# Repeated router weights of the second mixture: two 768 KB transfers per part, in two parts, in place of two 384 KB transfers in four parts

## The chip, the core and the metric

The kernel runs on one core of one Trainium2 chip. The metric is the device time of one execution in microseconds. Of the kernel before there are three timed runs and one profiled execution, with the trace that the rows below come from.

## The reference, cut to what matters

The model is a small fused network over 4 sequences of 4128 tokens with 64 features: an embedding stage, attention, a first mixture of experts, a retention stage and a second mixture of experts. The change touches the second mixture alone:

```python
def _L1_ffn_ref(x, Wg, bg, bias, W1, b1, W2, b2):
    x_flat = x.reshape(-1, D_MODEL)                       # 16512 tokens x 64
    gate_logits = x_flat @ Wg + bg + bias                 # 8 experts
    topk_vals, topk_idx = jax.lax.top_k(gate_logits, TOP_K)   # 2 of 8
    topk_w = jax.nn.softmax(topk_vals, axis=-1)
    combine = (jax.nn.one_hot(topk_idx, NUM_EXPERTS, dtype=x.dtype) * topk_w[..., None]).sum(axis=1)
    h = jax.nn.relu(jnp.einsum('td,edh->teh', x_flat, W1) + b1)
    y = jnp.einsum('teh,ehd->ted', h, W2) + b2
    out = jnp.einsum('ted,te->td', y, combine)
    return out.reshape(x.shape)
...
    h = h + _L1_ffn_ref(_layernorm(h, axis=-1), L1_ffn_Wg, L1_ffn_bg, L1_ffn_bias, L1_ffn_W1, L1_ffn_b1, L1_ffn_W2, L1_ffn_b2)
```

The router's weight of an expert is not negative, so it can be multiplied into the token ahead of the expert's first product. The kernel does that.

## The kernel before, in words

The tokens are worked on in 11 groups (`NG`). A group holds 3 token tiles of 128 for each of the 4 sequences, 1536 tokens in all. With features on partitions, two sequences lie side by side on the lower and the upper 64 partitions (`h` is 0 or 1) and a second index `c` picks the pair, so a group is two arrays of 128 x 384.

In the second mixture (`mix2_pe`, `mix2_v`, `mix2_s`, and `weights_spread` on SyncE) a group has 16 units on TensorE: `u = 8 c + e` for pair `c` and expert `e`. `hidden` (L587) multiplies the scaled tokens `zc` by an expert's first matrix, ScalarE applies the ReLU (L1230), and `outputs` (L596) multiplies by the second matrix. TensorE works on units by twos, and the `outputs` of two units come one step behind their `hidden`.

The scaled tokens are made by VectorE in `scale(g, par, q)` (L994), `q` from 0 to 7, two experts each: the normalised tokens `ztm` plus 1.0, times the router weights `cS`. The kernel keeps six 384-column places of `zc`, and `scale` runs two steps ahead of TensorE: the scales 0 and 1 of the next group stand at the end of a group's program on VectorE.

`cS` holds the router weights of a group, repeated over the 64 feature partitions: 128 partitions x 2 pairs x 8 experts x 384 tokens, 3 MB, in one copy only. It is filled through DRAM. When ScalarE has evacuated the small transposed weights `cT` of a group (L1171), SyncE writes them to DRAM (L1436, 48 KB), waits for that, and then reads them back with a broadcast over 64 partitions (L1443). In the kernel before this is done in four parts. A part is one pair `c` and one half of the experts, and has two DMAs, one for each half of the partitions, of 64 rows x 6144 bytes. A part has its own semaphore (`xcs_in0` to `xcs_in3`), and scales 0, 2, 4 and 6 wait for one each. Since `cS` has one copy, SyncE holds a part of the next group back until the two scales that read its old contents are done (`xzc_ready`). All transfers of SyncE stand in one queue, in the order of the program. Behind the fills of groups 6 and 10 the same queue has stores of the output.

The second mixture begins with `first_pe` and `first_s`: the router of group 0 is computed, its weights go through DRAM like the others, and only then TensorE can begin on `hidden`.

Of the kernel before, what the change touches and what calls it, by code (L numbers as in the profile page):

```python
# [40 lines left out]
TW = TG * P  # L41
# [8 lines left out]
def steps(eng, step):  # L50

    for g in range(NG):
        step(g, g % 2, g + 1 if g + 1 < NG else None, g + 2 if g + 2 < NG else None)


def late(g, n):

    return not isinstance(g, int) or g >= n


def build(nc, a, out, wd_dram, cb_dram):
    with ExitStack() as ctx:
        top = ctx

        def sb(name, shape, dt=F32, where=None):
            return (where or ctx).enter_context(nc.sbuf_tensor(name, shape, dt))

        def sem(name):
            return ctx.enter_context(nc.semaphore(name))
# [24 lines left out]
        def S(name):  # L94
            if name not in sems:
                sems[name] = sem(name)
            return sems[name]
# [20 lines left out]
        with embed:  # L118
# [14 lines left out]
                g=[P, D], b=[P, D], wT=[D, D], ob=[P, D], z=[P, D], zT=[D, P], o=[P, D], q=[P, D]).items()}  # L133
# [28 lines left out]
        cS = sb("cS", [P, 2, E, TW])  # L162
# [254 lines left out]
        def moe_sum_v(v, ph, g, par):  # L417

            link = chain(v, ph + "sum_v", g, 1)
            link(v.tensor_reduce(three(ln_sum[:, par]), grp(g), X, ALU.add))  # L420
            v.tensor_scalar(ln_mean[:, par], ln_sum[:, par], 1.0 / D, None, ALU.mult).then_inc(S(ph + "mean_ready"), 1)  # L421
# [455 lines left out]
        def top_two(v, ph, g):  # L877

            link = chain(v, ph + "top_v", g, 11)
            v.wait_ge(S(ph + "lg_ready"), g + 1)  # L880
            src = ps[:, bank[ph], 0:GT * E].rearrange("p (j e) -> p j e", e=E)
            if ph == "x":
                ins = v.tensor_tensor(R(0), src, row(lgb[:, 0:E]), ALU.add)
            else:
                ins = v.tensor_copy(R(0), src)
            ins.then_inc(S(ph + "lg_used"), 1)
            v.wait_ge(S(ph + "lg_used"), g + 1)
            cur = 0
            for n in range(2):
                link(v.tensor_reduce(rt[:, n, :], R(cur), X, ALU.max))  # L890
                yield
                link(v.tensor_tensor(R(1), R(cur), bce(rt[:, n, :]), ALU.is_equal))
                yield
                link(v.tensor_tensor(R(1), R(1), row(desc[:, :]), ALU.mult))
                yield
                link(v.tensor_reduce(rt[:, 2, :], R(1), X, ALU.max))
                yield
                link(v.tensor_tensor(R(2 + n), R(1), bce(rt[:, 2, :]), ALU.is_equal))
                yield
                if n == 0:  # L900
                    link(v.scalar_tensor_tensor(lg[:, 4, :], lg[:, 2, :], -1e30, lg[:, 0, :], ALU.mult, ALU.add))
                    cur = 4
                    yield
            v.tensor_tensor(rt[:, 3, :], rt[:, 0, :], rt[:, 1, :], ALU.subtract).then_inc(S(ph + "gap_ready"), 1)
            yield

        def weights(v, ph, g):

            link = chain(v, ph + "wgt_v", g, 4 if ph == "m" else 2)
            v.wait_ge(S(ph + "tanh_ready"), g + 1)  # L910
            v.tensor_scalar(rt[:, 6, :], rt[:, 4, :], -0.5, 0.5, ALU.mult, ALU.add)
            link(v.tensor_scalar(rt[:, 5, :], rt[:, 4, :], 0.5, 0.5, ALU.mult, ALU.add))
            v.tensor_tensor(R(2), R(2), bce(rt[:, 5, :]), ALU.mult)
            link(v.tensor_tensor(R(3), R(3), bce(rt[:, 6, :]), ALU.mult))
            yield
            if ph == "x":
                if late(g, 1):
                    v.wait_ge(S("xct_mm"), g)
                v.tensor_tensor(comb[:, :], lg[:, 2, :], lg[:, 3, :], ALU.add).then_inc(S("xcomb_ready"), 1)
                yield  # L920
                return
            link(v.tensor_tensor(comb[:, :], lg[:, 2, :], lg[:, 3, :], ALU.add))
            cj = comb[:, :].rearrange("p (j e) -> p j e", e=E).unsqueeze(2).to_broadcast([P, GT, 2, E])
            cs = combS[:, :, :].rearrange("p j (r x e) -> p j r x e", r=2, x=2)
            if late(g, 1):
                v.wait_ge(S(ph + "ct_mm"), g)
            link(v.tensor_scalar(cs[:, :, :, 0, :], cj, 1.0, None, ALU.mult))
            v.tensor_tensor(cs[:, :, :, 1, :], cj, cs[:, :, :, 0, :].bitcast(F32), ALU.subtract).then_inc(S(ph + "comb_ready"), 1)
            yield

        def add_chunk(v, ph, g, c):

            v.wait_ge(S(ph + "y_back"), 2 * g + c + 1)
            if ph == "m":
                v.wait_ge(S("mhz_added"), g + 1)
            dst = grp(g).rearrange("p (h c) t d -> p c h t d", c=2)[:, c]
            v.tensor_tensor(dst, dst, ps[:, 7, 0:TW].rearrange("p (t h d) -> p h t d", t=TG, h=2), ALU.add).then_inc(S(ph + "h_added"), 1)
# [46 lines left out]
        def mix2_v(v):  # L984
            U = 16

            def scale(g, par, q):

                if q % 2 == 0:
                    v.wait_ge(S("xcs_in%d" % (q // 2)), 32 * (g + 1))  # L990
                if 8 * g + q >= 3:
                    v.wait_ge(S("xh_mm"), U * g + 2 * q - 4)
                e, k = 2 * (q % 4), 2 * ((8 * g + q) % 3)
                v.scalar_tensor_tensor(zc[:, k:k + 2, :], ztm[:, par, q // 4, :].unsqueeze(1).to_broadcast([P, 2, TW]), 1.0, cS[:, q // 4, e:e + 2, :], ALU.add, ALU.mult).then_inc(S("xzc_ready"), 1)  # L994

            def step(g, par, ahead, far):
                top = top_two(v, "x", ahead) if ahead is not None else None
                wgt = weights(v, "x", ahead) if ahead is not None else None
                for k in range(U // 2):
                    if k + 2 < 8:  # L1000
                        scale(g, par, k + 2)
                    elif ahead is not None:
                        scale(ahead, 1 - par, k - 6)
                    if top is not None:
                        for _ in range((0, 6, 9)[k] if k < 3 else 0):
                            next(top, None)
                    if k == 2 and wgt is not None:
                        next(wgt)
                        next(wgt)
                    if k == 3 and far is not None:  # L1010
                        moe_sum_v(v, "x", far, par)
                    if k == 3 and late(g, 1):
                        add_chunk(v, "x", g - 1, 1)
                    if k == 5 and far is not None:
                        moe_var_v(v, "x", far, par)
                    if k == 6:
                        add_chunk(v, "x", g, 0)

            v.wait_ge(S("ret_added"), NT)
            for _ in top_two(v, "x", 0):  # L1020
                pass
            for _ in weights(v, "x", 0):
                pass
            v.wait_ge(S("xzt_ready"), 2)
            scale(0, 0, 0)
            scale(0, 0, 1)
            steps(v, step)
            add_chunk(v, "x", NG - 1, 1)
# [312 lines left out]
        def _(sp):  # L1341
# [54 lines left out]
            n = S("deepw_in")  # L1396
# [34 lines left out]
            def weights_spread(g):  # L1431

                if g >= 2:
                    sp.wait_ge(S("xcs_in3"), 32 * (g - 1))
                sp.wait_ge(S("xct_ready"), g + 1)
                sp.dma_start(cb_dram[g % 2].rearrange("b (e n) -> (b e) n", e=E), cT[:, g % 2, :]).then_inc(S("xct_put"), 16)  # L1436
                sp.wait_ge(S("xct_put"), 16 * (g + 1))
                for q in range(4):
                    c, e = q // 2, 4 * (q % 2)
                    if g >= 1:  # L1440
                        sp.wait_ge(S("xzc_ready"), 8 * (g - 1) + 2 * q + 2)
                    for h in range(2):
                        sp.dma_start(cS[64 * h:64 * h + 64, c, e:e + 4, :].rearrange("p e n -> p (e n)"),  # L1443
                                     cb_dram[g % 2, 2 * h + c, e * TW:(e + 4) * TW].partition_broadcast(64)).then_inc(S("xcs_in%d" % q), 16)

            def store_out(g0, g1):

# [6 lines left out]
            for g in range(NG):  # L1454
                weights_spread(g)
                if g == 6:
                    store_out(0, 4)
                if g == 10:
                    store_out(4, 8)
# [314 lines left out]
```

## Time and profile before

| | us |
|---|---|
| median of three runs | 1191.82 (1190.05 to 1194.76) |
| the profiled execution | 1190.87 |
| its span, first to last instruction | 1189.1 |
| TensorE busy in the span | 1056.7 (89%) |
| VectorE busy | 718.8 (60%) |
| ScalarE busy | 433.9 (36%) |

The profiled execution has 1.77 us outside of its span. The second mixture takes the last 335 us, from about 854 us on. Idle time of an engine is put down to what released it; on SyncE only the issue of a DMA is seen, and its time to landing stands apart.

### The profile page before, as it was taken

The numbers are of one execution on the slowest core, as the hardware profiler recorded it, in microseconds if no ns is written. First come the engines' busy times: TensorE is split into PE (matmuls) and PEld (weight loads), VectorE is DVE, ScalarE is ACT, GpSimd is POOL, SyncE is SP. The second block draws the span as 40 slices with busy tenths as digits, with TensorE's granted clock in tenths as the row PEclk, the third lists the DMA queues.
The fourth block names the chain that finished last, engine by engine and source line by source line (L and its number), as shares of the span: only waits on it lengthen the run. The fifth ranks groups of instructions, "written<-read, shape, count | busy, mean of one in ns | idle before, by whom it ended". The sixth has DMA issues, their size and how long they took to land.

```text
span 1189.1 us, 15216 instructions
## 1 busy us (share of the span) xinstructions
PE 1056.7 (89%) x5807; PEld 588.6 (49%) x5807; DVE 718.8 (60%) x1313; ACT 433.9 (36%) x640; POOL 250.7 (21%) x172
## 2 busy tenths in 40 slices
PE   2699957699999869999998899998499999999997
PEld 0234445477777634444443677776344444444442
DVE  1899689634444474666667588887355555555541
ACT  1010045233333334454444233222055555555543
POOL 1000034134444430000001244444211111111100
PEclk9799989799999978999999799999599999999999
DMA  8865030000000000000000000000165555574453
GB/s 182 196 152 120 0 84 1 1 2 1 1 1 2 27 0 1 1 1 1 1 1 1 14 28 28 28 28 1 44 138 114 116 112 117 115 164 109 109 131 68
DMA packets 41976, 66.49 MB, mean 56 GB/s; under 512 B 30608, under 2 KB 32624, under 8 KB 40112
## 3 DMA queue, kind: packets, MB, share of 16 engines
q1 hardware_dynamic: 41408, 64.86, 24.5%
q8 instruction: 47, 0.77, 0.3%
q10 hardware_dynamic: 432, 0.59, 0.2%
q14 instruction: 25, 0.20, 0.1%
q0 software_dynamic: 64, 0.07, 0.0%
HBM read 60.11 MB, written 5.36 MB: 55 GB/s over the span
## 4 chain that ended last, share of the span: by engine, by line
PE 70%; DVE 18%; issue 3%; POOL 3%; ACT 3%; DMA 2%; ACTq 0%; SPq 0%; DVEq 0%; POOLq 0%
PE ps L587 11%; PE ps L596 11%; PE ps L315 9%; PE ps L1506 7%; PE ps L516 5%; PE ps L535 5%; PE ps L326 3%; PE ps L468 3%; PE ps L301 3%; PE ps L526 2%; POOL rot L1319 2%; PE ps L459 2%; DVE rA L1041 2%; DVE ln_var L364 2%; PE ps L485 2%
## 5 line engine op out<-in xcount | busy, mean ns | idle before, releaser
L1230 ACT ACTIVATE hc<-ps 128x768 f32<-128x768 f32 x176 | 133.1, 808 | 141.9 <-PE ps L587 141.9
L408 POOL TENSOR_TENSOR ln_rs<-ln_ve,nhalf 128x12 f32<-128x12 f32 x44 | 100.8, 2290 | 346.5 <-DVE ln_ve L365 237.0
L994 DVE SCALAR_TENSOR_TENSOR zc<-ztm,cS 128x768 f32<-128x768 f32 x88 | 92.5, 1053 | 98.2 <-DMA cS<-router_weights 59.2
L587 PE MATMUL ps<-zc,gw1x 64*128 64x384 f32 x704 | 138.7, 513 | 9.4 <-DVE zc L994 9.4
L596 PE MATMUL ps<-hc,gw 128*64 128x384 f32 x704 | 132.7, 499 | 0.0
L948 DVE TENSOR_TENSOR hc<-hact,ps 128x768 f32<-128x768 f32 x88 | 83.9, 953 | 69.6 <-PE ps L526 51.1
L1197 ACT ACTIVATE hact<-ps,fb 128x768 f32<-128x768 f32 x88 | 79.3, 901 | 81.0 <-PE ps L516 80.9
L1506 PE MATMUL ps<-ring,ident 128*128 128x512 f32 x224 | 99.9, 608 | 4.7 <-DVE ring L1602 2.5
L819 DVE TENSOR_TENSOR zs<-sig,ps 128x768 f32<-128x768 f32 x44 | 42.0, 954 | 97.2 <-PE ps L315 97.2
L587 PEld LDWEIGHTS ps<-zc,gw1x 64*128 64x128 f32 x704 | 61.1, 187 | 67.6 <-issue 24.0
L433 POOL TENSOR_TENSOR lnbuf<-hid,ln_mean 128x768 f32<-128x768 f32 x22 | 33.0, 1502 | 230.5 <-DVE ln_mean L421 230.5
L596 PEld LDWEIGHTS ps<-hc,gw 128*64 128x64 f32 x704 | 42.8, 136 | 75.9 <-issue 55.5
L516 PE MATMUL ps<-ztm,fw 64*128 64x384 f32 x352 | 78.8, 526 | 0.0
L535 PE MATMUL ps<-hc,fw 128*64 128x384 f32 x352 | 77.1, 519 | 0.0
L1506 PEld LDWEIGHTS ps<-ring,ident 128*128 128x128 f32 x224 | 43.4, 195 | 60.7 <-issue 53.8
L1319 POOL TENSOR_TENSOR rot<-rA,rB 128x512 f32<-128x512 f32 x33 | 47.8, 1447 | 105.4 <-DVE rB L1042 105.4
L315 PE MATMUL ps<-ztH,wmH 128*128 128x384 f32 x176 | 64.7, 368 | 5.4 <-DVE wmL L811 5.4
L1602 DVE TENSOR_TENSOR ring<-rows,wdyn 128x2048 f32<-128x2048 f32 x28 | 62.6, 2284 | 1.2 <-PE ps L1506 1.1
L1133 ACT ACTIVATE sig<-ps,bgc 128x768 f32<-128x768 f32 x44 | 39.8, 904 | 62.5 <-PE ps L301 59.7
L315 PE MATMUL ps<-ztL,wmH 128*128 128x384 f32 x176 | 60.4, 343 | 0.0
L315 PE MATMUL ps<-ztH,wmL 128*128 128x384 f32 x176 | 60.2, 342 | 0.0
L404 ACT ACTIVATE lnbuf<-lnbuf 128x768 f32<-128x768 f32 x44 | 37.0, 842 | 45.7 <-DVE lnbuf L358 30.7
(220 smaller groups left out, 1694.6 us busy)
## 6 DMA issues: line engine op xcount, KB each, us to landing
cS<-router_weights SPq DMA_DIRECT2D x88, 384.0 KB, 8.7
rows<-in_x_rows_dram SPq DMA_DIRECT2D x24, 528.0 KB, 11.7
tabc<-in_tables_dram SPq DMA_DIRECT2D x11, 384.0 KB, 3.0
out_dram<-hid SPq DMA_DIRECT2D x8, 384.0 KB, 11.2
xch<-in_x_dram SPq DMA_DIRECT2D x2, 1024.0 KB, 10.0
lnbuf<-in_x_dram SPq DMA_DIRECT2D x2, 1024.0 KB, 22.1
wdyn<-dynamic_weights SPq DMA_DIRECT2D x8, 144.0 KB, 3.2
out_dram<-hid SPq DMA_DIRECT2D x4, 256.0 KB, 3.7
```

Of the source, the lines that this page charges most:

```text
L315: mm = pe.matmul(ps[:, 2 + 2 * (k % 2) + h, 0:TW], w[:, 2 * i + h, pair, P * mc:P * mc + P], z[:, g, pair, :], start=(n == 0), stop=(n == 5))
L408: p.tensor_tensor(ln_rs[:, par], ln_ve[:, par], nhalf[:, :], ALU.pow).then_inc(S(ph + "rs_ready"), 1)
L516: mm = pe.matmul(ps[:, 2 * (u % 2) + h, 0:TW], fw1[half[h], P * e:P * e + P], ztm[half[h], par, c, :], start=True, stop=True)
L535: mm = pe.matmul(ps[half[h], 6, 0:TW], fw2[:, e, :], hc[:, u % 4, h, :], start=False, stop=(e == 3), skip_group_check=True)
L587: mm = pe.matmul(ps[:, 2 * (u % 2) + h, 0:TW], gw1x[half[h], P * e:P * e + P], zc[half[h], k, :], start=True, stop=True)
L596: mm = pe.matmul(ps[half[h], 6, 0:TW], gw2[:, e, :], hc[:, u % 4, h, :], start=False, stop=(e == 7), skip_group_check=True)
L948: v.tensor_tensor(hc[:, u % 4], hact[:, u % 4], ps[:, 4:6, 0:TW], ALU.mult).then_inc(S("mhc_ready"), 1)
L994: v.scalar_tensor_tensor(zc[:, k:k + 2, :], ztm[:, par, q // 4, :].unsqueeze(1).to_broadcast([P, 2, TW]), 1.0, cS[:, q // 4, e:e + 2, :], ...
L1197: s.activation(hact[:, u % 4], ps[:, b:b + 2, 0:TW], ACT.Gelu, bias=fb1[:, e:e + 1]).then_inc(S("mh_act"), 1)
L1230: s.activation(hc[:, u % 4], ps[:, b:b + 2, 0:TW], ACT.Relu).then_inc(S("xh_act"), 1)
L1319: p.tensor_tensor(rot[:, t, :, :, :], rA[:, :, :, :], rB[:, :, :, :], ALU.add).then_inc(S("rot_ready"), 1)
L1506: mm = pe.matmul(ps[:, base + q, :], ident[:, :], ring[:, k % RING, 8 * q:8 * q + 8, :], start=(n == 0), stop=(n == NTERM - 1))
```

## The change

The two DMAs of a part become twice as long: a part is now a whole pair `c` with all 8 experts, 64 rows x 12288 bytes in each DMA, 768 KB. There are two parts with one semaphore each, 4 DMAs a group in place of 8, and 44 in place of 88 in all. VectorE waits ahead of scales 0 and 4, no longer ahead of 2 and 6. SyncE waits for scale 3 of the group before ahead of the first part, and for scale 7 ahead of the second. The bytes, the DRAM buffer and all other work stay.

```diff
             def scale(g, par, q):
 
-                if q % 2 == 0:
-                    v.wait_ge(S("xcs_in%d" % (q // 2)), 32 * (g + 1))
+                if q % 4 == 0:
+                    v.wait_ge(S("xcs_in%d" % (q // 4)), 32 * (g + 1))
                 if 8 * g + q >= 3:
                     v.wait_ge(S("xh_mm"), U * g + 2 * q - 4)
...
             def weights_spread(g):
 
                 if g >= 2:
-                    sp.wait_ge(S("xcs_in3"), 32 * (g - 1))
+                    sp.wait_ge(S("xcs_in1"), 32 * (g - 1))
                 sp.wait_ge(S("xct_ready"), g + 1)
                 sp.dma_start(cb_dram[g % 2].rearrange("b (e n) -> (b e) n", e=E), cT[:, g % 2, :]).then_inc(S("xct_put"), 16)
                 sp.wait_ge(S("xct_put"), 16 * (g + 1))
-                for q in range(4):
-                    c, e = q // 2, 4 * (q % 2)
+                for c in range(2):
                     if g >= 1:
-                        sp.wait_ge(S("xzc_ready"), 8 * (g - 1) + 2 * q + 2)
+                        sp.wait_ge(S("xzc_ready"), 8 * (g - 1) + 4 * c + 4)
                     for h in range(2):
-                        sp.dma_start(cS[64 * h:64 * h + 64, c, e:e + 4, :].rearrange("p e n -> p (e n)"),
-                                     cb_dram[g % 2, 2 * h + c, e * TW:(e + 4) * TW].partition_broadcast(64)).then_inc(S("xcs_in%d" % q), 16)
+                        sp.dma_start(cS[64 * h:64 * h + 64, c, :, :].rearrange("p e n -> p (e n)"),
+                                     cb_dram[g % 2, 2 * h + c, :].partition_broadcast(64)).then_inc(S("xcs_in%d" % c), 16)
```

On SyncE the fill of one group (here group 2) stands like this in the kernel before; `router_weights` is the DRAM buffer `cb_dram`, and `xcs_in`, `xzc_ready`, `xct_put` are the semaphores named above:

```order
L1436 DMA router_weights<-cT 32x384 [waits xct_ready,xcs_in3]
L1443 DMA cS<-router_weights 64x1536 [waits xzc_ready,xct_put]
L1443 DMA cS<-router_weights 64x1536
L1443 DMA cS<-router_weights 64x1536 [waits xzc_ready]
L1443 DMA cS<-router_weights 64x1536
L1443 DMA cS<-router_weights 64x1536 [waits xzc_ready]
L1443 DMA cS<-router_weights 64x1536
L1443 DMA cS<-router_weights 64x1536 [waits xzc_ready]
L1443 DMA cS<-router_weights 64x1536
```

After the change the same place reads:

```order
L1436 DMA router_weights<-cT 32x384 [waits xct_ready,xcs_in1]
L1442 DMA cS<-router_weights 64x3072 [waits xzc_ready,xct_put]
L1442 DMA cS<-router_weights 64x3072
L1442 DMA cS<-router_weights 64x3072 [waits xzc_ready]
L1442 DMA cS<-router_weights 64x3072
```

No other instruction moves on any engine; what moves is the bytes that stand ahead of each semaphore.

## Rows read from the trace of the kernel before

**Rows 1.** Stretch: us, busy us of PE, PEld, DVE, ACT, POOL, clock, DMA share, GB/s.
```profile
875.00:904.00 29.00, 29.00 (x162) 12.63 (x158) 14.40 (x34) 15.54 (x25) 5.86 (x3) 1.00 0.50 111
```

**Rows 2.** Waits from 850 us on: who, for what, us in total, times, longest.
```profile
DVE zc L994 <- DMA cS<-router_weights: 59.2, 19, 9.2
...
PE ps L587 <- DVE zc L994: 9.4, 1, 9.4
```

**Rows 3.** Timeline, group 0: start us, us, engine line op xcount [idle before, releaser].
```profile
855.55 4.94 SPq L1443 DMA_DIRECT2D cS<-router_weights  x8
861.65 1.83 DVE L994 SCALAR_TENSOR_TENSOR zc<-ztm,cS 128x768 f32<-128x768 f32 x2 [9.21 <-DMA cS<-router_weights]
862.76 2.93 PE L587 MATMUL ps<-zc,gw1x 64*128 64x384 f32 x8 [9.37 <-DVE zc L994]
...
865.41 0.96 DVE L994 SCALAR_TENSOR_TENSOR zc<-ztm,cS 128x768 f32<-128x768 f32 x1 [1.93 <-DMA cS<-router_weights]
```

**Rows 4.** Timeline: the fill of group 5, with group 4's scale 7 at 996.33.
```profile
995.38 0.31 SPq L1436 DMA_DIRECT2D router_weights<-cT  x1
...
996.33 0.96 DVE L994 SCALAR_TENSOR_TENSOR zc<-ztm,cS 128x768 f32<-128x768 f32 x1 [0.45 <-PE ps L587]
...
996.93 4.92 SPq L1443 DMA_DIRECT2D cS<-router_weights  x8
...
1002.74 1.10 DVE L994 SCALAR_TENSOR_TENSOR zc<-ztm,cS 128x768 f32<-128x768 f32 x1 [3.62 <-DMA cS<-router_weights]
...
1007.76 0.59 PE L587 MATMUL ps<-zc,gw1x 64*128 64x384 f32 x2
```

**Rows 5.** Timeline of TensorE: first matmuls of unit 0, groups 1 and 10.
```profile
892.11 0.59 PE L587 MATMUL ps<-zc,gw1x 64*128 64x384 f32 x2
...
1152.33 0.59 PE L587 MATMUL ps<-zc,gw1x 64*128 64x384 f32 x2
```

**Rows 6.** Timeline of VectorE: scale 2 of groups 1, 2, 4, 6, 7, 9, 10.
```profile
891.35 0.96 DVE L994 SCALAR_TENSOR_TENSOR zc<-ztm,cS 128x768 f32<-128x768 f32 x1 [1.27 <-DMA cS<-router_weights]
...
919.94 0.96 DVE L994 SCALAR_TENSOR_TENSOR zc<-ztm,cS 128x768 f32<-128x768 f32 x1 [1.44 <-DMA cS<-router_weights]
...
978.66 0.96 DVE L994 SCALAR_TENSOR_TENSOR zc<-ztm,cS 128x768 f32<-128x768 f32 x1 [2.30 <-DMA cS<-router_weights]
...
1035.71 0.96 DVE L994 SCALAR_TENSOR_TENSOR zc<-ztm,cS 128x768 f32<-128x768 f32 x1 [1.64 <-DMA cS<-router_weights]
...
1065.52 0.96 DVE L994 SCALAR_TENSOR_TENSOR zc<-ztm,cS 128x768 f32<-128x768 f32 x1 [2.48 <-DMA cS<-router_weights]
...
1122.24 0.96 DVE L994 SCALAR_TENSOR_TENSOR zc<-ztm,cS 128x768 f32<-128x768 f32 x1 [1.21 <-DMA cS<-router_weights]
...
1151.54 0.96 DVE L994 SCALAR_TENSOR_TENSOR zc<-ztm,cS 128x768 f32<-128x768 f32 x1 [1.82 <-DMA cS<-router_weights]
```

**Rows 7.** Fill of group 5: issue ns, first and last issue, issue to landing.
```profile
L1443 SPq DMA_DIRECT2D cS<-router_weights x8: 445/594/603, 996.9 to 1001.2; - x8
...
DMA to landing us min/median/max: 3.9/8.2/12.0
```

**Rows 8.** The same view of six queued 528 KB loads, rows of 8448 bytes.
```profile
L1345 SPq DMA_DIRECT2D rows<-in_x_rows_dram x6: 493/597/607, 88.3 to 91.4; - x6
...
DMA to landing us min/median/max: 5.3/10.0/14.6
```

**Rows 9.** The same view of two queued 1024 KB loads, rows of 16384 bytes.
```profile
L1349 SPq DMA_DIRECT2D lnbuf<-in_x_dram x2: 596/596/597, 40.2 to 40.8; - x2
...
DMA to landing us min/median/max: 20.2/22.1/24.0
```

**Rows 10.** Timeline of VectorE: scale 4 of group 5.
```profile
1016.73 0.96 DVE L994 SCALAR_TENSOR_TENSOR zc<-ztm,cS 128x768 f32<-128x768 f32 x1
```

**Rows 11.** Stretches as in Rows 1: the retention stage, and TensorE's start in group 0.
```profile
700.00:730.00 30.00, 27.53 (x222) 22.61 (x223) 25.63 (x59) 9.26 (x18) 12.32 (x9) 1.00 0.09 28
...
862.00:866.00 4.00, 3.24 (x10) 1.65 (x11) 2.07 (x3) 1.09 (x2) 0.00 (x0) 0.50 1.02 223
```

## The prediction

> **What bounds the kernel now.** I read the busy time by stretch first, then the waits of the second mixture, then the timeline of two groups. In the steady stretch TensorE is busy 29.00 of 29.00 us at the full clock [rows 1], and the first unit of a group starts every 28.91 us: 892.11 in group 1, 1152.33 in group 10, (1152.33 - 892.11) / 9 [rows 5]. The bound of the stage is TensorE's own work, and nothing later in a group can win back a delay put into it.
>
> The waits show who is near that bound. VectorE waits 59.2 us in 19 places for the transfers into `cS`, but TensorE waits for VectorE's scaled tokens once only, 9.4 us, at the start [rows 2]. So in the ten later groups the transfers' lateness is covered, and in group 0 it is paid in full. The question is how much cover there is.
>
> In group 5 the write of the small weights is issued at 995.38, the first fill at 996.93 (1.55 later), and TensorE starts unit 0 at 1007.76, 12.38 after the write [rows 4]. Both ends hang on TensorE's own program, so this distance stands in every group. From a scale's start to TensorE's first matmul on it pass 862.76 - 861.65 = 1.11 us [rows 3]. So whatever scale 0 waits for has 12.38 - 1.55 - 1.11 = 9.72 us from the first issue to its landing. Today it waits for two transfers of 384 KB and starts at 1002.74, 5.81 after the first issue, with 3.9 us to spare [rows 4].
>
> **The transfers.** The eight fills of group 5 land 3.9 us after the first issue at 996.9, the last 12.0 after 1001.2 [rows 7], so they follow one another by (1013.2 - 1000.8) / 7 = 1.77 us each, though issued 0.6 apart: the queue is full, and bytes decide. Loads of 528 KB follow by (106.0 - 93.6) / 5 = 2.48 us [rows 8], loads of 1024 KB by (64.8 - 60.4) = 4.4 us [rows 9].
>
> **The change, part by part.** (1) The wait of scale 0. It now covers what the first four transfers covered, 1536 KB. When the fourth lands today can be seen from scale 2, which waits for it: its start is the landing, or a later bound of it. This gives the time by the same bytes in the same queue.
>
> Group 0: scale 2 starts at 865.41, scale 0 at 861.65 [rows 3]. Scale 0 moves to where scale 2 is: +3.76 us, and TensorE, which was waiting for it, with it. From then on everything in the group stands behind TensorE. All of it is paid.
>
> Groups 1 to 10: TensorE would like to start unit 0 at 892.11 + 28.913 (g - 1). It could start 1.11 after the landing. From [rows 6]: group 1, 891.35 + 1.11 - 892.11 = 0.35 late; group 2, 0.03; group 4, 0.92; group 6, 0.14; group 7, 1.04; group 10, 0.32; group 9 is 0.07 early. In the same view of groups 3, 5 and 8 scale 2 starts 0.14 us or more ahead of the edge (I count 0.15, 0.14, 0.14). Sum of the late ones: 2.80 us. TensorE has no idle time, so this too is paid: the cover of 3.9 us is used up almost exactly.
>
> Queued behind the waiting scale 0 on VectorE are the addition of the group's first half (L937), scales 1, 2 and 3, then the router. TensorE uses one scale every 28.91 / 8 = 3.6 us on the mean, VectorE makes one in 0.96 us [rows 6], and the addition between them has half the columns. So VectorE catches up behind the landing as fast as TensorE asks, and the router waits for TensorE's logits as before. These cost nothing.
>
> (2) The waits of scales 2 and 6 go. Scale 2 was not on TensorE's path; it now stands behind scale 1 instead. Nothing gained.
>
> (3) The second part. Scale 4 waits for the whole second pair, which is all landed at 1001.2 + 12.0 = 1013.2; scale 4 starts at 1016.73 for reasons of the router ahead of it [rows 7, 10]. 3.5 us of cover, cost nothing.
>
> (4) SyncE. The second part's wait moves from scale 5 to scale 7 of the group before. Scale 7 ends at 996.33 + 0.96 = 997.29 [rows 4]; the third issue would stand at about 998.1, two issues after 996.93. Even if held back some us, it would only stand behind the first pair's bytes. Behind it are the stores and the next group's write, both of which wait for later things. The first part waits for scale 3, long done. Four issues of 0.6 us each go, from a sequencer that nobody waits for. Nothing.
>
> (5) Size. That four transfers become two of twice the size may shift the landing by some s. No 768 KB transfer is in the trace, so I bound it. By the rate of the 528 KB loads a pair takes 2 x 768 / 528 x 2.48 = 7.22 us, by that of the 1024 KB ones 2 x 768 / 1024 x 4.4 = 6.60, against 4 x 1.77 = 7.08 today: -0.48 to +0.14. The first landing less one transfer's time is 3.9 - 1.77 = 2.1 us at 384 KB and 5.3 - 2.48 = 2.8 us at 528 KB [rows 7, 8]: 0 to +0.7. Together s is between -0.48 and +0.84. I take +0.2: rows of 12288 bytes are nearest in length to the 8448 of the 528 KB loads for the rate, while the source and the target are those of the 384 KB ones, which speaks for little added at the start.
>
> s moves group 0 and every group that is late, or becomes so. At +0.2: 3.76 + 0.2 = 3.96, and the late groups 0.55 + 0.23 + 0.05 + 1.12 + 0.06 + 0.34 + 1.24 + 0.06 + 0.13 + 0.52 = 4.30.
>
> **Sum**, against the profiled execution's 1190.87: 3.96 + 4.30 = 8.26, so 1199.1 us. That execution is 0.95 below the median of the three runs, 1191.82, and their scatter is 4.7 us; I leave the forecast on the profile's own footing. About 0.5%, 6.0 us, is what a measurement of this kernel can tell from no change. The sum passes that at s = -0.1 (3.66 + 2.27).
>
> **The rivals.**
>
> The cover holds (not slower). Each queued transfer may carry a cost of its own, and half of them go. The rows: 4.4 us at 1024 KB and 1.77 at 384 KB leave 1.77 - 384 x (4.4 - 1.77) / 640 = 0.19 us apiece, and the rate bound gives s = -0.48. Then group 0 pays 3.28, and of the others only groups 4 (0.44) and 7 (0.56) are late: 4.3, so 1195.2 us. It decides from s below -0.1, that is, if the second transfer lands within 9.6 us of the first issue in most groups. For it: the two 1024 KB loads. Against: the six 528 KB loads, whose rate is that of the fills. The Trainium skill, SBUF — State Buffer, section "The DMA setup-cost knee", goes further: each DMA pays about 2 us whatever its size, so one should coalesce. By its fit (2 us + bytes / 436 GB/s) two transfers would take 7.6 us and four 11.6, an estimate by which no steady group would be late and the kernel would end near 1192.7. The trace doesn't bear this out: 1.77 us from landing to landing is less than that fixed part alone.
>
> Stalls cost the clock. After its long wait in group 0 TensorE runs at 0.50 of its clock, 1.2 GHz, from 862 to 866, and the eight matmuls of unit 0 and 1 take 2.93 us [rows 3, 11]. If each of ten stalls cost half of such a stretch, 2 us, the sum would be 8.3 + 20 = 28, so 1219 us. Against: in the retention stage TensorE idles 2.5 of 30 us, and the clock stands at 1.00 [rows 11]; my stalls are about 1.2 us or less in 28.9.
>
> The change doesn't do what it says, or helps: that needs the pair to land in 5.8 us, as the two smaller ones do. No row of a transfer to 64 partitions shows twice the rate. It would give 1190.9, and only scatter could call that faster.
>
> **How the numbers follow.** Forecast (late groups and group 0, over 6.0 us): 0.61, 1199.1 us. Cover holds: 0.31, 1195.2. Clock: 0.05, 1219. No effect: 0.03, 1190.9. The range goes from 1194.0, the second case less a us of scatter, to 1204.6, where s is +0.7, the whole start-up difference of [rows 8] (4.46 + 9.30 = 13.8). Slower by over 0.5%: 0.61 + 0.05 = 0.66; within: 0.31; faster: 0.03, the last case and scatter together.
>
> **What would show it.** In group 0 the start of scale 0 some 10 us after the first issue (now 6.1) and TensorE's one wait at about 13.3 us in place of 9.4. New rows of TensorE waiting for `zc` (L994), in some groups and not in all, 0.1 to 1.3 us each, most in groups 4 and 7. Waits of VectorE for `cS` at scale 0 of 7 to 8 us a group, and none at scales 2 and 4. The period of a group between 28.9 and 30.2 us. I am wrong if TensorE's waits after group 0 are absent (cover holds) or above 1.5 us in every group (transfers of that size are slower than any here), or if scale 4 waits for its transfer.

## The result, and the profile after

| | before | after |
|---|---|---|
| median, us (7 runs each) | 1191.82 (1188.19 to 1197.67) | 1200.18 (1197.50 to 1202.07) |
| the profiled execution | 1190.87 | 1197.50 |
| its span | 1189.1 | 1195.7 |
| from the write of group 0's small weights to the end | 335.13 | 343.81 |

The ratio is 1.0067, 95% interval 1.0051 to 1.0083: about 8.0 us slower. The forecast was 1199.1.

The last row of the table is the one to read, because the work ahead of the second mixture has nothing to do with the change. In the profile of after it happened to be 2.14 us shorter (the write is issued at 851.85, before at 853.99), and so the spans differ by 6.6 us only. The stage itself grew by 8.68 us.

The waits of after from 850 us on (who, for what, us in total, times, longest) answer to [rows 2]:

```profile
DVE zc L994 <- DMA cS<-router_weights: 98.8, 12, 13.0
...
PE ps L587 <- DVE zc L994: 17.4, 7, 13.2
```

TensorE waited once before, for 9.4 us. Now it waits 13.2 us once and 4.2 us in six other places. VectorE's waits became fewer and longer: 13.0 in group 0, one of 3.8 at scale 4 of group 10, and (98.8 - 13.0 - 3.8) / 10 = 8.2 on the mean at scale 0 of the ten later groups, a little over the 7 to 8 that were forecast.

The timeline of group 0 (start us, us, engine line op xcount [idle before, releaser]) answers to [rows 3]:

```profile
851.85 0.33 SPq L1436 DMA_DIRECT2D router_weights<-cT  x1
...
853.41 2.44 SPq L1442 DMA_DIRECT2D cS<-router_weights  x4
...
863.30 2.69 DVE L994 SCALAR_TENSOR_TENSOR zc<-ztm,cS 128x768 f32<-128x768 f32 x3 [12.99 <-DMA cS<-router_weights]
...
864.40 2.93 PE L587 MATMUL ps<-zc,gw1x 64*128 64x384 f32 x8 [13.15 <-DVE zc L994]
```

Scale 0 starts 863.30 - 853.41 = 9.89 us after the first issue, before 861.65 - 855.55 = 6.10. The scales 0, 1 and 2 now stand in one row without a gap: all their data came together.

Group 4 is the worst of the steady groups, in the same columns:

```profile
969.36 0.31 SPq L1436 DMA_DIRECT2D router_weights<-cT  x1
...
970.91 2.36 SPq L1442 DMA_DIRECT2D cS<-router_weights  x4
...
982.19 0.96 DVE L994 SCALAR_TENSOR_TENSOR zc<-ztm,cS 128x768 f32<-128x768 f32 x1 [9.09 <-DMA cS<-router_weights]
983.30 0.92 PE L587 MATMUL ps<-zc,gw1x 64*128 64x384 f32 x4 [1.48 <-DVE zc L994]
```

From the write to unit 0 it took 983.30 - 969.36 = 13.94 us, where the cover of [rows 4] has 12.38: 1.56 us late. The stretches of group 1 and of group 4 (columns of [rows 1]) show what a late group costs TensorE, and that the clock stays at 1.00 all the same:

```profile
875.00:904.00 29.00, 28.34 (x158) 12.48 (x156) 13.76 (x32) 15.16 (x23) 5.85 (x3) 1.00 0.51 111
962.00:991.00 29.00, 27.52 (x153) 12.41 (x153) 14.14 (x28) 15.16 (x23) 5.21 (x3) 1.00 0.51 111
```

The fill of group 5 answers to [rows 7]; this is the on-time case:

```profile
L1442 SPq DMA_DIRECT2D cS<-router_weights x4: 444/588/617, 1001.4 to 1003.1; - x4
...
DMA to landing us min/median/max: 5.9/10.7/15.2
```

The first transfer lands at 1001.4 + 5.9, the last at 1003.1 + 15.2, so they follow one another by 11.0 / 3 = 3.7 us, a little over twice the 1.77 of half the size.

By the same measure as for group 4, the lateness of groups 1 to 10 is 0.72, 0.10, 0.40, 1.56, 0, 0.31, 1.42, 0, 0.07 and 0.30 us, 4.88 in all. Group 0 takes 12.56 us from its write to unit 0 in place of 8.77: 3.79. The sum, 3.79 + 4.88 = 8.67, is the 8.68 of the stage.

### The profile page after: what moved, and what is told of

Same layout as the page of the kernel before. It is cut to its first block, busy times and chain, and to the rows that moved or that the text cites. A ratio compares the mean times of both kernels' runs of the same rounds, so it can differ in the third digit from the quotient of the medians.

```text
span 1195.7 us, 15151 instructions
## 1 busy us (share of the span) xinstructions
PE 1056.0 (88%) x5807; PEld 589.4 (49%) x5807; DVE 716.7 (60%) x1313; ACT 433.6 (36%) x640; POOL 250.7 (21%) x172
## 4 chain that ended last, share of the span: by engine, by line
PE 63%; DVE 19%; DMA 8%; issue 3%; ACT 3%; POOL 3%; SPq 0%; ACTq 0%; DVEq 0%; POOLq 0%
PE ps L315 9%; PE ps L587 8%; PE ps L596 8%; PE ps L1505 7%; DMA cS<-router_weights 6%; PE ps L516 5%; PE ps L535 5%; PE ps L326 3%; PE ps L468 3%; PE ps L301 3%; PE ps L526 2%; POOL rot L1319 2%; DVE rA L1041 2%; PE ps L459 2%; DVE ln_var L364 2%
## 5 line engine op out<-in xcount | busy, mean ns | idle before, releaser
L994 DVE SCALAR_TENSOR_TENSOR zc<-ztm,cS 128x768 f32<-128x768 f32 x88 | 90.4, 1048 | 111.6 <-DMA cS<-router_weights 98.8
L948 DVE TENSOR_TENSOR hc<-hact,ps 128x768 f32<-128x768 f32 x88 | 83.9, 953 | 66.7 <-PE ps L526 48.4
```

Of the source, the lines that this page charges most:

```text
L948: v.tensor_tensor(hc[:, u % 4], hact[:, u % 4], ps[:, 4:6, 0:TW], ALU.mult).then_inc(S("mhc_ready"), 1)
```

## The experiments

In all of them "late" means the time from a group's write to its unit 0 beyond the on-time value, summed over groups 1 to 10. Line numbers shift by a few in some kernels: L996 and L998 are the scale, L994 before.

**The two halves of the sum, apart.** One kernel keeps the four small parts in group 0 and uses the two large ones after it; the other does the reverse. `n` is the number of parts:

```diff
+                n = 4 if g == 0 else 2      # e1; in e2: 2 if g == 0 else 4
+                for q in range(n):
+                    w = 16 // n
+                    c, e = q * w // 8, q * w % 8
```

> The changed kernel, but group 0 is filled in four parts of 384 KB transfers as before; groups 1 to 10 in two parts of 768 KB. Measure: the second mixture from the write of group 0's small weights to the last instruction, 335.1 us before and 343.8 after. Theory (cover: group 0 pays its longer first wait of 3.8 us, and groups 1 to 10 pay where the second transfer of a pair lands later than 9.7 us after the first issue, 4.9 us in sum): 340.0 us, TensorE's wait in group 0 back at 9.4 us, and 4 to 5 us of waits for zc in the later groups. Rival (all of the loss comes from the start, the later waits are given back by TensorE): 335 to 336.

> The kernel before, but group 0 is filled in two parts of 768 KB transfers; groups 1 to 10 in four parts as before. Cover theory: 335.1 + 3.8 = 338.9 us for the second mixture, one wait of TensorE for zc, of 13.2 us, and none later. Rival (the larger transfers disturb what comes behind them, or the clock returns later): above 340, or waits in later groups too.

With group 0 fine (e1) the ratio is 1.0040 (1.0025 to 1.0055); with group 0 coarse (e2) it is 1.0029 (1.0017 to 1.0040). Together 0.69%, against 0.67% for the whole change. TensorE's waits for scaled tokens, of the first and of the second kernel:

```profile
PE ps L587 <- DVE zc L996: 13.2, 5, 9.6
```

```profile
PE ps L587 <- DVE zc L996: 13.0, 1, 13.0
```

The first has the old wait of 9.6 and 3.6 us in four others (late: 4.1 us); the second has the long wait and none after it (late: 0). So both halves of the sum are there, about equal, and they add. The stage of e2's profile is longer than before's by 5.44 us though, of which its start explains 3.65; the rest, 1.8 us, is a clock that came back later (last section).

**Small transfers with the wide waits.** Eight transfers of 384 KB as before, but two semaphores, each waited for at 64 a group:

```diff
-                if q % 2 == 0:
-                    v.wait_ge(S("xcs_in%d" % (q // 2)), 32 * (g + 1))
+                if q % 4 == 0:
+                    v.wait_ge(S("xcs_in%d" % (q // 4)), 64 * (g + 1))
```

> The changed kernel's two waits and two semaphores, but with the eight transfers of 384 KB of the kernel before. Cover theory (bytes ahead of the wait decide, their cutting little): fourth transfer lands where it did before, group 0 pays 3.8, the later groups 2.8 us and about 0.1 us of restart each time: 335.1 + 7.2 = 342.3 us, 1.5 below the changed kernel, which is what the doubled size costs. Rival (the size of the transfers is what costs): 335 to 337. Rival (each queued transfer carries a cost of its own): above 343.8.

The ratio is 1.0054 (1.0037 to 1.0070), and the waits are of the same kind as in after:

```profile
PE ps L587 <- DVE zc L994: 15.2, 4, 13.2
```

Group 0 takes 12.64 us from write to unit 0, as much as with the large transfers. The late groups give 2.3 us in place of 4.88; but this sum also differs between kernels that fill groups 1 to 10 alike (4.1 in e1, 2.8 in e11 below), so the 2.6 us between them can't be put down to the size. The loss therefore comes from how many bytes stand ahead of the semaphore, and hardly from the size of the transfers that carry them. The difference between the two ratios lies inside their intervals. For the size term I took the fourth landing, or the pair's, after the first issue, in groups 1 to 10 of all thirteen profiles: 80 groups with small transfers have a mean of 9.80 us and a median of 9.71, 50 groups with large ones 9.94 and 9.77. The size costs 0.06 to 0.14 us, which with a standard error of 0.08 is hardly told from nothing; a gain it is not.

**More cover.** In after, the transposition that yields the small weights is moved ahead of the `outputs` of its step on TensorE:

```diff
+                    if v == 3 and ahead is not None:
+                        turn_comb(pe, "x", ahead)
                     for u in (2 * v - 2, 2 * v - 1):
...
-                    if v == 3 and ahead is not None:
-                        turn_comb(pe, "x", ahead)
```

> The changed kernel with one thing moved: TensorE transposes the small weights (L478) of the next group ahead of the outputs of the same step and not behind them, 1.4 us earlier; ScalarE evacuates them behind the activation it is at, so the write is issued about 1.0 us earlier and the cover grows from 9.7 to about 10.7 us. Cover theory: only the groups that were late by more than 1.0 us (4 and 7) stay late, 1.0 us in sum, group 0 as changed: 335.1 + 3.8 + 1.0 = 339.9 us. Rival (the later waits come from the transfers themselves or TensorE's restart, not from cover): 343 to 344 as the changed kernel.

The time from write to unit 0 rises from 12.38 to 13.51 us, 1.13 more cover, and the late groups vanish but for 0.35 us in group 1:

```profile
PE ps L587 <- DVE zc L994: 13.5, 2, 13.2
```

The ratio falls to 1.0033 (1.0015 to 1.0051), that of e2, where group 0 alone pays. So the steady loss is a matter of about 1 us of cover. Group 0 has none, and its 12.60 us stand.

**Less cover.** Before (e4) and after (e5) with the same transposition, and its evacuation, one step later:

```diff
-                    if v == 3 and ahead is not None:
+                    if v == 4 and ahead is not None:
                         turn_comb(pe, "x", ahead)
...
-                    if k == 4 and ahead is not None:
+                    if k == 5 and ahead is not None:
                         evac_comb(s, "x", ahead, 1 - par)
```

> The kernel before (four parts of 384 KB transfers) with the write of the small weights later: TensorE transposes them (L478) one step later, ScalarE evacuates them one step later, so the write is issued about 3.5 us later and the cover, 9.7 us from the first issue to the landing that scale 0 waits for, falls to about 6.2. Cover theory: scale 0 starts 5.8 to 6.5 us after the first issue in the kernel before, so only a group near 6.5 is late: 0 to 1 us in sum, 335 to 336 us from group 0's write to the end. Rival (the place of the write in TensorE's program costs by itself): several us.

> The changed kernel (two parts of 768 KB transfers) with the same later write, cover about 6.2 us. Cover theory: the pair lands about 10.2 us after the first issue, so each of ten groups is 4.0 us late: 335.1 + 3.8 + 40 = 379 us from group 0's write to the end, and waits of TensorE for zc of about 3.9 us in each group. Rival (a stall costs the clock): the period of a group grows by more than its stall, clock below 1.00 in those stretches, above 390. Rival (TensorE's order absorbs part of a stall): below 365.

The cover fell by 2.93 us (12.38 to 9.45). Before bears that: ratio 1.0007 (0.9992 to 1.0022), late 1.1 us in two groups. Its spare of 3.9 us [rows 4] was real. After doesn't: 1.0412 (1.0379 to 1.0444), and every group waits. TensorE's waits in e4 and in e5:

```profile
PE ps L587 <- DVE zc L994: 10.5, 3, 9.5
```

```profile
PE ps L587 <- DVE zc L994: 44.5, 11, 13.3
```

That is 32.0 us of lateness, but the stage grew by 48.4 us over before's. Group 0's longer start is 3.9 of it; the remaining 12.5 us are TensorE's clock, in group 0 and after six of the ten later stalls. The stretch of e5 behind the stall of group 1, and of group 3:

```profile
902.00:906.00 4.00, 4.00 (x17) 1.34 (x13) 2.05 (x3) 1.99 (x3) 0.00 (x0) 0.57 0.94 197
967.00:971.00 4.00, 4.00 (x17) 1.35 (x13) 2.06 (x3) 2.11 (x3) 0.00 (x0) 0.57 0.94 197
```

TensorE is busy throughout, at a granted clock of 0.57 on the mean: most of the stretch at 1.2 GHz. The stalls ahead of a loss were 2.73, 2.75, 2.83, 2.92, 3.88 and 4.57 us; after 2.71, 2.89, 2.94 and 3.00 us it kept the clock. The rival by which stalls cost the clock has the right mechanism, then, but the stalls in after's later groups, 1.48 us at most, did not cost the clock.

**A smaller first wait.** If the bytes ahead of group 0's semaphore decide, fewer of them must help. The first part of group 0 becomes two pairs of 192 KB, and scale 1 waits for the second pair:

```diff
+                if g == 0 and q == 1:
+                    v.wait_ge(S("wd_in0"), 96)
...
-                    for h in range(2):
+                    for f in range(2 if g == 0 and q == 0 else 1):
+                        n = 2 if g == 0 and q == 0 else 4
+                        for h in range(2):
```

> The kernel before with group 0's first part cut the other way, into two transfers pairs of 192 KB for scale 0 and scale 1; all else as before. Cover theory (bytes ahead of the first wait): scale 0 of group 0 starts 1.8 us sooner, 4.3 us after the first issue in place of 6.1, TensorE's first wait 7.6 in place of 9.4 us, and nothing else changes: 333.3 us, 1.8 below the kernel before, apart from when the clock returns in group 0. Rival (a queued transfer has a cost of its own): no gain.

The first wait is 7.7 us, against 9.4 before and 13.2 after:

```profile
PE ps L587 <- DVE zc L996: 7.7, 1, 7.7
```

Write to unit 0 takes 7.07 us in place of 8.77, and the ratio is 0.9985 (0.9968 to 1.0002): 1.8 us less, which is the size of the gain but not separate from nothing. In the profiled execution the clock came back 16.4 us after unit 0, and group 0 lasted 35.03 us, so this profile speaks for the wait and not for the kernel's time.

**Two queues for the first fill.** Group 0's DMAs for the upper partitions are issued by ScalarE instead of SyncE, beside the others:

```diff
             first_s(s, "x")
+            s.wait_ge(S("xct_put"), 16)
+            for q in range(4):
+                c, e = q // 2, 4 * (q % 2)
+                s.dma_start(cS[64:128, c, e:e + 4, :].rearrange("p e n -> p (e n)"),
+                            cb_dram[0, 2 + c, e * TW:(e + 4) * TW].partition_broadcast(64)).then_inc(S("xcs_in%d" % q), 16)
```

> The kernel before, with group 0's transfers to the upper 64 partitions issued from ScalarE's queue, beside those to the lower 64 on SyncE's. If one queue in order is what keeps the transfers at 384 KB in 1.77 us, and the two halves of the partitions can be filled side by side, scale 0 starts about 4.3 us after the first issue in place of 6.1 (gain 1.8 us). If the sixteen engines are shared alike, 6 us as before, or worse, since both first parts then stand beside half of the second ones.

Group 0 on its two queues:

```profile
856.26 2.44 SPq L1448 DMA_DIRECT2D cS<-router_weights  x4
856.26 2.67 ACTq L1255 DMA_DIRECT2D cS<-router_weights  x4
...
862.59 1.83 DVE L994 SCALAR_TENSOR_TENSOR zc<-ztm,cS 128x768 f32<-128x768 f32 x2 [9.44 <-DMA cS<-router_weights]
```

Both issue at 856.26, and the landings take turns: 4.46 us (SyncE), 6.24 (ScalarE), 8.32 (SyncE), 10.67 (ScalarE) after it. Scale 0 starts 6.33 us after the first issue, 6.10 before. Ratio 1.0000 (0.9987 to 1.0013). The bytes of one stretch of time decide here too, not the queue: a second queue brought no gain. The Trainium skill, DMA: Bandwidth & Descriptors, section "Rules for kernel authors", says that two transfers to the two partition halves serialize. The landings agree: 4.46 and 6.24 us for the two halves of the first part, 1.78 apart.

**TensorE kept busy in the first wait.** To set the clock apart from the wait, matmuls whose results nobody reads are added behind `first_pe`: 8 in e7's kernel (e9), 10 in before (e10), 14 in after (e11):

```diff
             first_pe(pe, "x")
+            for n in range(8):
+                pe.matmul(ps[:, 7, 0:TW], ident[:, :], ztm[:, 0, n % 2, :], start=True, stop=True, skip_group_check=True)
```

> e7_first_half_size (group 0's first part in pairs of 192 KB) with eight matmuls of 128 x 384 added on TensorE, whose results nobody reads, in its wait for the first scaled tokens of the second mixture. Theory: in group 0 TensorE starts at 0.50 of its clock, and when the clock comes back differs from run to run (3.3 to 16.4 us after the first unit in the profiles so far, the period of group 0 29.2 to 35.0 us); busy through the wait, it starts at 1.00, unit 0 and 1 take 1.56 in place of 2.93 us, and the period of group 0 is about 27.7 us. First wait's end 1.8 us sooner than in the kernel before: 335.1 - 1.8 - 1.7 = 331.6 us from group 0's write to the end, ratio 0.995. Rival (the clock doesn't return for such work): as e7, 333 to 339.

> The kernel before with ten such matmuls in that wait. Theory: clock 1.00 at unit 0, 335.1 - 1.7 = 333.4 us, less scatter between runs; ratio 0.997. If the clock is not what scatters group 0, as before: 335 to 338.

> The changed kernel with fourteen such matmuls in that wait, which is 3.8 us longer. With the clock's return taken out of both, the change is seen alone against e10: 3.8 us in group 0 and the late groups' 4 to 5, 8.3 us, 341.7 us from group 0's write to the end, ratio to the kernel before 1.004. Rival (a longer idle stretch of TensorE costs clock as well, and is part of the change's price): the distance of the two is 4 to 6 us.

Group 0 of e9, with the added matmuls in the first row, and the stretch that begins there:

```profile
854.72 6.67 PE L630 MATMUL ps<-ztm,ident 128*128 128x384 f32 x16
...
861.68 0.96 DVE L998 SCALAR_TENSOR_TENSOR zc<-ztm,cS 128x768 f32<-128x768 f32 x1 [7.70 <-DMA cS<-router_weights]
...
862.79 1.56 PE L587 MATMUL ps<-zc,gw1x 64*128 64x384 f32 x8 [1.40 <-DVE zc L998]
```

```profile
862.00:866.00 4.00, 2.35 (x14) 1.40 (x14) 1.60 (x2) 1.90 (x3) 0.00 (x0) 1.00 1.02 229
```

The clock is 1.00 from unit 0 on, and the first eight matmuls take 1.56 us, not the 2.93 of [rows 3]. Ratios: e9 0.9964 (0.9951 to 0.9977), e10 0.9981 (0.9971 to 0.9991). In both profiles group 0 lasts 27.93 us, against 29.35 in before's. e9 has a median of 1187.42 us beside the 1191.20 of before, and is faster than before and after. In e11 the added matmuls ended 2.25 us ahead of unit 0, and the clock fell at 864.0, just behind it:

```profile
863.00:867.00 4.00, 3.26 (x11) 1.48 (x11) 3.02 (x4) 1.85 (x3) 0.00 (x0) 0.63 1.01 212
```

Its ratio is 1.0068 (1.0056 to 1.0080), like after's own. So it doesn't tell what the change costs at a kept clock; the number of matmuls was too small for that. Its late groups sum to 2.8 us, where after has 4.88 and e1 4.1, though all three fill groups 1 to 10 alike.

## Why the prediction came true, point by point

*Step 1, group 0.* 3.96 us were forecast, 3.79 measured. Moving scale 0 to where scale 2 stood was the whole of it (9.89 us after the first issue; 865.41 - 855.55 = 9.86 from [rows 3]). Shown by e2 and, from the other side, by e7.

*Step 1, the late groups.* 4.30 us were forecast, 4.88 measured, with groups 4 and 7 the latest, as forecast (1.12 and 1.24, measured 1.56 and 1.42). Shown by e1, and by e6, where 1.13 us of cover take it away. The mechanism is shown; that one profile came within 0.6 us of the forecast is in part luck, since the three profiles with these fills (after, e1, e11) have 4.88, 4.1 and 2.8, 3.9 on the mean. Two periods, 30.47 and 30.33 us, lie just above the 30.2 that I named. In the profiles before and after, a packet of an instruction load (on queue q8, which the profile lists as "instruction", apart from the kernel's data) lies inside group 4's fill; the DMA queues of after in that fill (queue, kind: packets, MB, share of 16 engines):

```profile
q1 hardware_dynamic: 222, 2.33, 88.3%
q8 instruction: 1, 0.02, 0.7%
```

Group 7's fill has one too, and so has group 1's, the third latest; group 5's in before has none. These three groups hold 3.7 of the 4.88 us. Over groups 1 to 10 of all thirteen profiles, 34 fills have a q8 packet between the first issue and the landing taken above: they land at 10.25 us (small transfers) and 10.69 (large), the 96 others at 9.60 and 9.75, and all 15 landings of 10.5 us or more are among the 34. It is the packet and not the place of the group: group 7 of e6, whose fill met none, landed at 9.63. In five groups such a packet stood between the write and the first fill instead, and that distance was 2.37 to 3.23 us in place of 1.53 to 1.58. Group 7 of e11 is one of them, 1.38 us late with a pair that landed 9.89 us after its first issue:

```profile
1055.91 0.33 SPq L1438 DMA_DIRECT2D router_weights<-cT  x1
...
1058.65 2.37 SPq L1444 DMA_DIRECT2D cS<-router_weights  x4
```

Packets of the other instruction queue, q14, as in the fills of groups 3 and 6, don't go with a delay of that size: the 25 fills that have only those land at 9.54 and 9.81. So the latest groups are those that met a q8 packet. That it holds back one of the 16 engines, and with it the whole pair, is argued only; no run here was made to move such a packet.

*Steps 2 to 4.* Nothing was forecast, and the sum of the stage leaves nothing for them. But the condition "if scale 4 waits for its transfer" came true in group 10:

```profile
1165.57 0.96 DVE L994 SCALAR_TENSOR_TENSOR zc<-ztm,cS 128x768 f32<-128x768 f32 x1 [3.79 <-DMA cS<-router_weights]
```

TensorE needed that scale at 1171.90 only, so it cost nothing. I had looked at VectorE's start of scale 4 for the cover of 3.5 us, and not at TensorE's need of it, which gives much more; the condition was too strict.

*Step 5, the size.* +0.2 us was taken, +0.06 to +0.14 measured over 130 groups, inside the bounds; without the fills that met a q8 packet it is 9.75 - 9.60 = 0.15. In after's own profile the steady landings had a mean of 10.19 against 9.89 before, 0.30 more; the 0.10 above what I took, in some eight groups, is about the 0.6 us by which the late groups came out higher than forecast.

*The rivals.* The cover did not hold (e1, e6). By the Trainium skill, SBUF — State Buffer, section "The DMA setup-cost knee", each transfer pays about 2 us, so half as many transfers should have landed earlier. For queued transfers no run here shows that: 768 KB follow one another by 3.73 us on the mean, 384 KB by 1.78. The prediction's estimate from that fit, 7.6 us for the pair, was also too low in its rate: it took 436 GB/s, while 384 KB in 1.77 us are 222 GB/s, and the pair landed after 9.94 us on the mean. No stall of after cost the clock behind group 0 (in e5, with stalls of 2.71 to 4.57 us, six of ten did). The change does what it says. The line of 6.0 us, below which the forecast counted a difference as lost in scatter, was drawn too wide: the interval of the result is 1.9 us to either side.

*What was missed.* I treated group 0's clock as the same before and after. In these two profiles it was: it came back 3.6 and 3.8 us after unit 0. But it varies from execution to execution, by more than any term of my sum. That the runs show 0.67% where the sum gives 8.26 / 1190.87 = 0.69% suggests that over several executions it took about the same from both kernels; one profile of each could not have told that, and no run separates it from the scatter of the late groups.

## What to carry to other kernels

Before merging transfers, add up the bytes that stand ahead of each semaphore and look at the first consumer: in a full queue, as here, the landing goes by bytes, and a wider wait is a later one. Cover is the distance from the issue to the consumer's own need, not to the engine's next start; if the new landing takes it up to within a us, count the scatter of the landings group by group, since an engine that is the bound pays each one. Where TensorE waits once at a stage's start, a smaller first transfer together with matmuls that keep its clock up was worth 0.36% here (e9), while the wider waits that came with fewer DMAs cost 0.67%.

## What the runs showed of the hardware that was not expected

The clock's return at the start of group 0 scatters. Counted from unit 0, TensorE was back at 2.4 GHz after 3.6 us in before, 3.8 in after, 3.4 in e1, 3.3 in e8, but after 8.2 in e2, 8.2 in e4, 7.9 in e3, 8.9 in e6, 8.0 in e5 and 16.4 in e7. A stretch of 4 us that begins 3.2 us behind unit 0 in before, and 3.6 us in e2:

```profile
866.00:870.00 4.00, 3.42 (x23) 2.06 (x21) 1.24 (x2) 2.99 (x5) 0.00 (x0) 0.95 1.04 227
```

```profile
869.00:873.00 4.00, 3.42 (x12) 1.69 (x11) 0.31 (x1) 1.89 (x4) 0.00 (x0) 0.50 0.25 49
```

The busy time is the same 3.42 us, but for 23 matmuls in the one and for 12 in the other: the clock is 0.95 and 0.50. And of e7, from 7.8 us behind its unit 0 on:

```profile
868.00:872.00 4.00, 4.00 (x16) 3.13 (x14) 0.91 (x4) 0.81 (x1) 0.00 (x0) 0.50 0.31 74
872.00:876.00 4.00, 4.00 (x11) 1.27 (x12) 3.21 (x11) 0.00 (x0) 0.00 (x0) 0.50 0.00 0
876.00:880.00 4.00, 4.00 (x24) 1.71 (x20) 1.46 (x6) 1.85 (x4) 0.00 (x0) 0.93 0.00 0
```

TensorE is busy without a gap from 868 to 876 and still runs at 0.50; group 0 then takes 35.03 us in place of 29.35. With the clock kept up by other matmuls it takes 27.93 (e9, e10). Whether a longer first wait makes a late return likelier stays open: of the kernels with the short wait three of five came back early (before, e1, e8), of those with the long one one of five (after), which is too few to tell.
